# A four-layer graph network on one core: the adjacency's split product replaced by a plain float32 one, loops written out

## The chip, the cores and the metric

The kernel runs on one core of a Trainium2 chip. The metric is the device time of one execution in microseconds (us), lower is better. TensorE multiplies, VectorE (DVE), ScalarE (ACT) and GpSimd (POOL) work on vectors, SyncE (SP) issues transfers.

## The reference

Four layers work on x (4096 x 128) with one adjacency adj (4096 x 4096, float32, some 9 entries a row not zero). Each adds its result to x, and takes `h = relu(layernorm(x))` as its input.

```python
# layer 0, GCN: both sides scaled by the degree
adj_hat = adj + I;  d = 1 / sqrt(sum(adj_hat, axis=1))
x = x + relu((adj_hat * d[:, None] * d[None, :]) @ (h @ W0) + b0)
# layer 1, attention
logits = adj * (f1[:, None] + f2[None, :])
coefs = softmax(leaky_relu(logits, 0.01) - 1e9 * (adj <= 0), axis=1)
x = x + coefs @ h
# layer 2, GCN
x = x + relu((d2[:, None] * adj_hat * d2[None, :]) @ h @ W2)
# layer 3, hyperbolic
u = h_add(h_mul(h, embed), embed_bias)
neigh = exp_map_zero(adj @ log_map_zero(u))
x = x + h_add(h_mul(concat(h, neigh), layer), layer_bias)
```

f1 and f2 come from a second input of 4096 x 256 and small weights. Layers 0, 2 and 3 each hold one product adj @ (4096 x 128) in float32. For these each tile of adj must stand with its columns on the partitions, so it has to be transposed first.

## The kernel before

**Tiling.** The 4096 rows are 32 tiles of 128, and four tiles are a block (8 blocks of 512 rows). SyncE brings adj block by block into `ring`, four quarters of 2 MB. A dense layer goes over its blocks, and in each over the 32 column tiles j. One such pair is a step; there are 256 in each of the layers 0, 2 and 3.

**A step.** TensorE turns the four 128 x 128 pieces of column tile j into the PSUM buffer TP (L464, in layer 0 L565; `turned` counts them). ScalarE copies TP to `hi` in the format float32r (L744, L705), VectorE then takes TP less `hi` into `lo` (L1055, L1011), and TensorE adds three products of 512 columns into OT: features hi by `hi`, features hi by `lo`, features lo by `hi` (L485 to L487, in layer 0 L588 to L590). The product of step k is issued behind the turns of step k + 3 (LAG is 3); TP, `hi` and `lo` have four buffers each. The features are split in the same way: YA in layers 0 and 2 (L963 and L967), YB in layer 3 (L1155, L1158, L1161).

**The identity.** In layers 0 and 2 a block's own features are added by products with an identity: in the last step of a block eight products of 128 columns, one of the high and one of the low half for each of the four tiles (L585, L482). In layer 2 they read copies, `stage_hi` and `stage_lo`, that VectorE makes in each block (L977, L978).

**Layer 0** has two halves. In the first, while adj arrives and its rows are summed for the degrees, the blocks 1 to 7 take the columns below their diagonal (112 steps), and ScalarE keeps the partial sums (`keep_part`). In the second every block takes the rest (144 steps). Its code is straight.

**Layer 1** (`attend`) goes over 32 row tiles. Per tile and half row (2048 columns) ScalarE makes the bend (L715), GpSimd adds f2B (L1352), and VectorE does three operations on the half row: scale by adj (L1235), mask (L1242), add and row maximum (L1246). ScalarE takes exp (L864); TensorE turns the result (L611), ScalarE copies it (L873), and TensorE multiplies it with H in plain float32 (L626). Between these VectorE finishes a block's rows and makes the features of layer 2 (`take_attention`, `norm_steps`).

**Layers 2 and 3** are `gcn_pass(1)` and `gcn_pass(2)`. Behind a block's last product the stages of its rows follow at fixed steps j of the next blocks, on each engine's own queue: `weigh` at step 5, `turn_h` at 18, `embed_h` at 20, `take_pq` at 22, tanh at 28, and so on, with small operations on GpSimd in between (`post2`, `post3`). The product of layer 3 that uses the features of the last block (step 28 of its block 0) must wait until all stages of layer 2's last block are done; ScalarE and VectorE finish them in one go there.

**Order and loops.** Every engine has one queue in program order, with semaphores between them; there is no scheduler. `blocks_loop` writes the first pair of blocks (or eight attention tiles) out and runs the other three in a hardware loop, in attention and in layers 2 and 3. In a loop the semaphore targets are computed in registers, and `settle` adds a tiny operation (L651, L926, L1302) to carry such a wait. The setup before layer 0 has plain float32 products of 512 columns (L456).

Of the kernel before, what the change touches and what calls it, by code (L numbers as in the profile page):

```python
# [17 lines left out]
F32 = mybir.dt.float32  # L18
# [6 lines left out]
P = 128  # L25
# [15 lines left out]
TAKE_SUMS, STAGE, WEIGH = 3, 4, 5  # L41
# [28 lines left out]
def build(nc, x_d, adj_d, w0_d, b0_d, in2_d, w1_d, w2_d, b2_d, w3_d, b3_d, wg2_d, emb_d, lay_d, eb_d, lb_d, out_d):  # L70
    ctx = ExitStack()
    with ctx:
# [9 lines left out]
        YA = [sb("YA_hi", [P, TILES, F], F32R), sb("YA_lo", [P, TILES, F], F32R)]  # L82
# [21 lines left out]
        stage_hi = sb("stage_hi", [P, R4, F], F32R)  # L104
        stage_lo = sb("stage_lo", [P, R4, F], F32R)
# [6 lines left out]
        idr = sb("idr", [P, P], F32R)  # L112
# [58 lines left out]
        hi = sb("hi", [P, BUFS, ROWS], F32R)  # L171
        lo = sb("lo", [P, BUFS, ROWS], F32R)
# [6 lines left out]
        YB = [sb("YB_hi", [P, TILES, F], F32R), sb("YB_lo", [P, TILES, F], F32R)]  # L179
# [18 lines left out]
        ident_r = sem("ident_r")  # L198
# [27 lines left out]
        yhi_ready = sem("yhi_ready")  # L226
        y_ready = sem("y_ready")
        turned = sem("turned")
        hi_done = sem("hi_done")
        lo_done = sem("lo_done")  # L230
        spent = sem("spent")
        staged = sem("staged")
# [40 lines left out]
        y3_scaled = sem("y3_scaled")  # L273
# [75 lines left out]
        def _(sp):  # L349
# [4 lines left out]
            def load_pass(base, after):  # L354


                for c in range(QUARTERS):
                    after(c)
                    load(0, c)
                with sp.Fori(1, BLOCKS) as s:  # L360
# [46 lines left out]
            with sp.Fori(1, TILES // 2) as u:  # L407
# [21 lines left out]
        def _(pe):  # L429
# [37 lines left out]

            def product(p, s, e, j, first_block):
                y_hi, y_lo = FEATURES[p]
# [99 lines left out]
            def product0(k, r, j):  # L569
# [10 lines left out]
                pe.wait_ge(lo_done, k + 1)  # L580
                y_hi, y_lo = YA
                if r >= BELOW and j == j2 - 1:
                    for i in range(R4):
                        for y in YA:
                            pe.matmul(OT[r % 2][:, i * P:(i + 1) * P], y[:, b * R4 + i, :], idr[:, :], start=False,  # L585
                                      stop=False, skip_group_check=True)
                a_hi, a_lo = hi[:, k % BUFS, :], lo[:, k % BUFS, :]
                pe.matmul(OT[r % 2][:, :], y_hi[:, j, :], a_hi, start=(j == j1), stop=False)  # L588
                pe.matmul(OT[r % 2][:, :], y_hi[:, j, :], a_lo, start=False, stop=False)  # L589
                pe.matmul(OT[r % 2][:, :], y_lo[:, j, :], a_hi, start=False, stop=(j == j2 - 1)).then_inc(spent, 1)  # L590

            pe.wait_ge(ident_r, 1)
# [56 lines left out]
        def _(act):  # L649
# [7 lines left out]
            act.activation(idr[:, :], idf[:, :], ACT.Copy).then_inc(ident_r, 1)  # L657
# [41 lines left out]
            def split_hi0(k):  # L699
# [5 lines left out]
                act.activation(hi[:, k % BUFS, :], TP[k % BUFS][:, :], ACT.Copy).then_inc(hi_done, 1)  # L705
# [13 lines left out]
            for s in range(1, BLOCKS):  # L719
                r = run_of_block(s)  # L720
                for c in range(QUARTERS):
                    for i in range(QT):
                        if i < column_blocks_below(s, c):
                            split_hi0(RUN_START[r] + c * QT + i)
# [7 lines left out]
            for k in range(RUN_START[BELOW], STEPS):  # L732
                split_hi0(k)
# [3 lines left out]
            def split_hi(p, s, j, first):  # L737

                act.wait_ge(turned, s * TILES + (p * STEPS + j + 1))
# [4 lines left out]
                act.activation(hi[:, j % BUFS, :], TP[j % BUFS][:, :], ACT.Copy).then_inc(hi_done, 1)  # L744
# [87 lines left out]
            def gcn_pass(p):  # L832
# [6 lines left out]
                def body(q, first):  # L839
                    for k in range(2 * TILES):  # L840
                        e, j = divmod(k, TILES)
                        split_hi(p, q * 2 + e, j, first and e == 0)
# [81 lines left out]
        def _(dve):  # L924
# [31 lines left out]
            def ln_relu(prep, s, b):  # L956
# [5 lines left out]
                else:  # L962
                    dve.tensor_scalar(tiles_of(YA[0], s), yw[:, :, :], 0.0, None, ALU.max).then_inc(yhi_ready, 1)  # L963

            def ln_lo(prep, s):
                dve.wait_ge(yhi_ready, s + (prep // 2 * BLOCKS + 1))
                dve.scalar_tensor_tensor(out=tiles_of(YA[1], s), in0=yw[:, :, :], scalar=0.0,  # L967
                                         in1=tiles_of(YA[0], s).bitcast(F32), op0=ALU.max, op1=ALU.subtract)\
                   .then_inc(y_ready, 1)
# [3 lines left out]

            def stage(p, s):

                dve.wait_ge(spent, s * TILES + p * STEPS)
                dve.tensor_scalar(stage_hi[:, :, :], tiles_of(YA[0], s).bitcast(F32), 1.0, None, ALU.mult)  # L977
# [534 lines left out]
```

## Time and profile before

| what | us |
|---|---|
| runs: median (lowest to highest, 3 runs) | 1826.15 (1825.89 to 1828.66) |
| profiled execution, first to last instruction (span) | 1823.1 |
| setup and first half of layer 0 | 0 to 240 |
| second half of layer 0 | 240 to 420 |
| attention | 420 to 1123 |
| layer 2 | 1123 to 1454 |
| layer 3 | 1454 to 1784 |
| last block's chain and output | 1784 to 1823 |

The page gives the profiled execution's span and no time of its own beyond it; the median of the runs is 3.05 us longer. Busy times are shares of what an engine executes; TensorE's records are pipelined, so the distance from one start to the next tells the pace, and not the duration. Weight loads (PEld) overlap with products.

### The profile page before, as it was taken

What the parts mean: (1) busy time and instruction counts of PE and PEld (TensorE: products, weight loads), DVE (VectorE), ACT (ScalarE), POOL (GpSimd) and SP (SyncE); (2) the same over time, 40 slices, a digit from 0 to 9 for tenths busy, and PEclk for the clock granted to TensorE, in tenths of its full rate; (3) what the DMA queues carried; (4) which work ended last, traced back from release to release, by engine and by line L of the source; (5) the groups of instructions that cost most, each with busy time, mean ns of one, the idle gap of its engine ahead of it and who ended that gap; (6) DMA issues with size and microseconds to landing.
All of it is one profiled execution on the core that took longest, in us unless ns stands there. A gap on an engine that the chain in (4) does not pass through costs nothing.

```text
span 1823.1 us, 28306 instructions
## 1 busy us (share of the span) xinstructions
PE 1396.5 (77%) x8966; PEld 1212.0 (66%) x8966; DVE 1459.2 (80%) x2102; ACT 1035.8 (57%) x1884; POOL 777.3 (43%) x1421
## 2 busy tenths in 40 slices
PE   6378989992565556574746569999999978999991
PEld 3367878881565556564746568888888856888881
DVE  4899957878999999999999994667776754667662
ACT  3467754452655556474646455566666654666662
POOL 0111030005565464545454630056666563455545
PEclk9689999996788787787879789999999998999996
DMA  9998755560322313132223134655555553556630
GB/s 334 379 394 336 277 185 208 208 231 23 116 93 93 137 49 138 69 116 92 92 92 120 70 132 184 231 185 201 214 186 213 199 185 127 217 211 230 229 128 12
DMA packets 77229, 316.23 MB, mean 173 GB/s; under 512 B 3296, under 2 KB 12640, under 8 KB 73056
## 3 DMA queue, kind: packets, MB, share of 16 engines
q1 hardware_dynamic: 76432, 315.11, 46.7%
q8 instruction: 44, 0.72, 0.2%
q10 hardware_dynamic: 720, 0.13, 0.0%
q14 instruction: 33, 0.27, 0.0%
HBM read 313.13 MB, written 2.10 MB: 173 GB/s over the span
## 4 chain that ended last, share of the span: by engine, by line
PE 34%; DVE 28%; issue 18%; POOL 13%; DMA 3%; SPq 2%; POOLq 1%; ACT 1%; DVEq 0%; ACTq 0%
PE TP L464 7%; DVE R L1242 6%; PE TP L565 5%; DVE ring L1235 5%; POOL ps L1381 4%; DVE e_over L1235 4%; PE OT L485 4%; PE OT L487 3%; DVE yw L951 3%; PE OT L486 3%; PE OT L588 3%; PE OT L589 3%; DMA ring<-in_adj_dram 3%; PE OT L590 3%; POOL spare L1302 3%
## 5 line engine op out<-in xcount | busy, mean ns | idle before, releaser
L626 PE MATMUL OT<-H,ET 128*128 128x128 f32 x2048 | 316.3, 304 | 255.1 <-ACT ET L873 254.4
L1055 DVE TENSOR_TENSOR lo<-TP,hi 128x512 fp32r<-128x512 f32 x512 | 348.5, 688 | 181.6 <-ACT hi L744 179.1
L626 PEld LDWEIGHTS OT<-H,ET 128*128 128x128 f32 x2048 | 286.3, 216 | 272.6 <-ACT ET L873 268.7
L744 ACT ACTIVATE hi<-TP 128x512 fp32r<-128x512 f32 x512 | 300.5, 595 | 207.0 <-PE TP L464 205.7
L464 PE MATMUL TP<-idf,ring 128*128 128x128 f32 x2048 | 306.7, 272 | 0.0
L464 PEld LDWEIGHTS TP<-idf,ring 128*128 128x128 f32 x2048 | 254.2, 140 | 66.9 <-issue 0.4
L705 ACT ACTIVATE hi<-TP 128x512 fp32r<-128x512 f32 x256 | 151.7, 597 | 144.4 <-PE TP L565 137.6
L1011 DVE TENSOR_TENSOR lo<-TP,hi 128x512 fp32r<-128x512 f32 x256 | 172.6, 687 | 62.1 <-ACT hi L705 58.6
L1352 POOL TENSOR_TENSOR ring<-ring,f2B 128x2048 f32<-128x2048 f32 x32 | 166.7, 5229 | 102.9 <-ACT ring L715 102.9
L565 PE MATMUL TP<-idf,ring 128*128 128x128 f32 x1024 | 159.6, 281 | 22.2 <-DMA ring<-in_adj_dram 22.2
L565 PEld LDWEIGHTS TP<-idf,ring 128*128 128x128 f32 x1024 | 132.0, 145 | 60.4 <-DMA ring<-in_adj_dram 16.9
L873 ACT ACTIVATE ET<-TP 128x512 f32<-128x512 f32 x256 | 142.9, 592 | 23.9 <-PE TP L611 22.2
L1302 POOL TENSOR_TENSOR spare<-half 128x1 f32<-128x1 f32 x398 | 87.3, 219 | 143.6 <-ACT sink L752 112.9
L588 PE MATMUL OT<-hi,YA_hi 128*128 128x512 f32 x256 | 125.8, 491 | 28.7 <-DVE lo L1011 11.1
L485 PE MATMUL OT<-hi,YB_hi 128*128 128x512 f32 x256 | 122.9, 480 | 22.0 <-DVE YB_lo L1161 21.3
L1352 POOL TENSOR_TENSOR e_over<-e_over,f2B 128x2048 f32<-128x2048 f32 x16 | 96.0, 6024 | 75.4 <-ACT e_over L715 75.4
L485 PE MATMUL OT<-hi,YA_hi 128*128 128x512 f32 x256 | 122.0, 476 | 4.3 <-DVE lo L1055 4.3
L1242 DVE TENSOR_SCALAR R<-ring 128x2048 f32<-128x2048 f32 x64 | 121.3, 1895 | 0.0
L1235 DVE SCALAR_TENSOR_TENSOR ring<-ring,f 128x2048 f32<-128x2048 f32 x32 | 110.7, 3458 | 1.4 <-issue 1.0
L864 ACT ACTIVATE ring<-ring,negm 128x2048 f32<-128x2048 f32 x32 | 64.1, 2002 | 78.9 <-DVE negm L1252 78.9
L951 DVE TENSOR_SCALAR yw<-xw,mv,rs 128x128 f32<-128x128 f32 x128 | 92.5, 767 | 17.2 <-POOL rs L1323 17.1
L1323 POOL TENSOR_TENSOR rs<-ve,nhalf 128x4 f32<-128x4 f32 x16 | 16.4, 1027 | 207.1 <-DVE ve L945 205.5
(193 smaller groups left out, 3147.0 us busy)
## 6 DMA issues: line engine op xcount, KB each, us to landing
ring<-in_adj_dram SPq DMA_DIRECT2D x144, 2048.0 KB, 8.0
ring<-in_adj_dram SPq DMA_DIRECT2D x4, 1024.0 KB, 5.2
H<-in_L_gnn_inlayer_dram SPq DMA_DIRECT2D x2, 1024.0 KB, 8.4
e_beside<-in_L_gnn_inlayer_dram SPq DMA_DIRECT2D x2, 1024.0 KB, 13.1
out_dram<-X SPq DMA_DIRECT2D x8, 256.0 KB, 6.6
W<-in_L_gnn_W_dram ACTq DMA_DIRECT2D x1, 128.0 KB, 2.7
W<-in_L_gnn_W_dram SPq DMA_DIRECT2D x1, 64.0 KB, 11.9
W<-in_L_gnn_weight_dram SPq DMA_DIRECT2D x1, 64.0 KB, 11.1
```

Source lines behind the costliest of these rows:

```text
L464: mm = pe.transpose(TP[j % BUFS][:, r * P:(r + 1) * P], quarter[c][:, r, (j % QT) * P:(j % QT + 1) * P], idf[:, :])
L485: pe.matmul(OT[e][:, :], y_hi[:, j, :], a_hi, start=(j == 0), stop=False)
L565: mm = pe.transpose(TP[k % BUFS][:, i * P:(i + 1) * P], quarter[slot][:, i, (j % QT) * P:(j % QT + 1) * P], idf[:, :])
L588: pe.matmul(OT[r % 2][:, :], y_hi[:, j, :], a_hi, start=(j == j1), stop=False)
L626: mm = pe.matmul(OT[i // R4][:, r * P:(r + 1) * P], ET[:, g % BUFS, k, :], H[:, g * R4 + k, :], start=(g == 0 and k == 0), stop=(g == GROU ...
L705: act.activation(hi[:, k % BUFS, :], TP[k % BUFS][:, :], ACT.Copy).then_inc(hi_done, 1)
L744: act.activation(hi[:, j % BUFS, :], TP[j % BUFS][:, :], ACT.Copy).then_inc(hi_done, 1)
L1011: dve.tensor_tensor(lo[:, k % BUFS, :], TP[k % BUFS][:, :], hi[:, k % BUFS, :].bitcast(F32), ALU.subtract).then_inc(lo_done, 1)
L1055: dve.tensor_tensor(lo[:, j % BUFS, :], TP[j % BUFS][:, :], hi[:, j % BUFS, :].bitcast(F32), ALU.subtract).then_inc(lo_done, 1)
L1235: dve.scalar_tensor_tensor(out=lg[:, half_of], in0=lg[:, half_of], scalar=f1[:, bass.ds(t, 1)], in1=a[:, half_of], op0=ALU.add, op1=ALU.mult)
L1242: dve.tensor_scalar(R[:, :], a[:, half_of], 0.0, MASKED, ALU.is_le, ALU.mult).then_inc(biased, 1)
L1352: pool.tensor_tensor(LG[i % 4][:, half_of], LG[i % 4][:, half_of], f2B[:, half_of], ALU.add)\
```

## The change

- Turned tiles are copied once, without a split, into `at` (float32): even tiles by ScalarE, odd ones by VectorE. Each copy waits for the turns and for the buffer's last product. VectorE no longer waits for ScalarE there.
- The three products become one plain float32 product of 512 columns. The features YA and YB are one float32 tensor each; the operations for their low halves and the separate high half go.
- The identity products read YA and the float32 identity `idf`: four instead of eight. The copies `stage_hi` and `stage_lo` go.
- Every hardware loop is written out, on all five engines, so all semaphore targets are constants.
- Tensors keep their sizes: `at` and `beyond` lie where `hi` and `lo` were, `spare_y` where the stage was. YA and YB take half of the space.

```diff
-        YA = [sb("YA_hi", [P, TILES, F], F32R), sb("YA_lo", [P, TILES, F], F32R)]
+        YA = sb("YA", [P, TILES, F])
...
         def blocks_loop(eng, body):
 
-            body(0, True)
-            with eng.Fori(1, BLOCKS // 2) as q:
-                body(q, False)
+            for q in range(BLOCKS // 2):
+                body(q, q == 0)
...
+            def copied(k):
+
+                if k % 2:
+                    pe.wait_ge(copied_dve, k // 2 + 1)
+                else:
+                    pe.wait_ge(copied_act, k // 2 + 1)
...
-                pe.wait_ge(lo_done, s * TILES + (p * STEPS + j + 1))
+                copied(s * TILES + p * STEPS + j)
                 if p == 1 and j == TILES - 1:
-                    pe.wait_ge(staged, s + 1)
                     for r in range(R4):
-                        for part in (stage_hi, stage_lo):
-                            pe.matmul(OT[e][:, r * P:(r + 1) * P], part[:, r, :], idr[:, :], start=False, stop=False,
-                                      skip_group_check=True)
-                a_hi, a_lo = hi[:, j % BUFS, :], lo[:, j % BUFS, :]
-                pe.matmul(OT[e][:, :], y_hi[:, j, :], a_hi, start=(j == 0), stop=False)
-                pe.matmul(OT[e][:, :], y_hi[:, j, :], a_lo, start=False, stop=False)
-                pe.matmul(OT[e][:, :], y_lo[:, j, :], a_hi, start=False, stop=(j == TILES - 1)).then_inc(spent, 1)
+                        pe.matmul(OT[e][:, r * P:(r + 1) * P], y[:, s * R4 + r, :], idf[:, :], start=False, stop=False,
+                                  skip_group_check=True)
+                pe.matmul(OT[e][:, :], y[:, j, :], at[:, j % BUFS, :], start=(j == 0), stop=(j == TILES - 1))\
+                  .then_inc(spent, 1)
...
-            def split_lo(p, s, j):
-
-                dve.wait_ge(hi_done, s * TILES + (p * STEPS + j + 1))
-                dve.tensor_tensor(lo[:, j % BUFS, :], TP[j % BUFS][:, :], hi[:, j % BUFS, :].bitcast(F32),
-                                  ALU.subtract).then_inc(lo_done, 1)
+            def copy(p, s, j, first):
+
+                if j % 2 == 0:
+                    return
+                dve.wait_ge(turned, s * TILES + (p * STEPS + j + 1))
+                if first and j < BUFS and p == 1:
+                    dve.wait_ge(et_used, ESTEPS)
+                else:
+                    dve.wait_ge(spent, s * TILES + (p * STEPS + j - BUFS + 1))
+                dve.tensor_copy(at[:, j % BUFS, :], TP[j % BUFS][:, :]).then_inc(copied_dve, 1)
...
-                    dve.tensor_tensor(tw[:, :, :], hv[:, :, :], per_row(sc1[:, :]), ALU.mult).then_inc(y3_scaled, 1)
-                if j == 1:
-                    dve.wait_ge(y3_scaled, s + 1)
-                    dve.tensor_scalar(tiles_of(YB[0], s), tw[:, :, :], 1.0, None, ALU.mult).then_inc(yhi_ready, 1)
-                if j == 2:
-                    dve.wait_ge(yhi_ready, s + (2 * BLOCKS + 1))
-                    dve.tensor_tensor(tiles_of(YB[1], s), tw[:, :, :], tiles_of(YB[0], s).bitcast(F32),
-                                      ALU.subtract).then_inc(y_ready, 1)
+                    dve.tensor_tensor(tiles_of(YB, s), hv[:, :, :], per_row(sc1[:, :]), ALU.mult).then_inc(y_ready, 1)
```

Layer 0's `product0`, `split_hi0` and `split_lo0` change in the same way, and so does the making of YA (`ln_relu` alone, without `ln_lo`).

TensorE's queue in layer 2, a step in the middle of a block, before (TP holds the turned pieces):

```order
L464 MATMUL TP<-idf,ring 128x128 x4
L477 REGISTER_ALU
L485 MATMUL OT<-hi,YA_hi 128x512 [waits lo_done]
L486 MATMUL OT<-lo,YA_hi 128x512
L487 MATMUL OT<-hi,YA_lo 128x512
L464 MATMUL TP<-idf,ring 128x128 x4
```

and after:

```order
L457 MATMUL TP<-idf,ring 128x128 x4
L482 MATMUL OT<-at,YA 128x512 [waits copied_act]
L457 MATMUL TP<-idf,ring 128x128 x4
L482 MATMUL OT<-at,YA 128x512 [waits copied_dve]
L457 MATMUL TP<-idf,ring 128x128 x4
```

Three products and the register operation for their wait have become one product, which waits for ScalarE and VectorE by turns.

VectorE's queue in layers 2 and 3, where a block's features YB for layer 3 are made (tw is a scratch tile), before:

```order
L1055 TENSOR_TENSOR lo<-TP,hi 128x512 [waits hi_done]
L1155 TENSOR_TENSOR tw<-hv,sc 128x512 [waits s_ready]
L1054 REGISTER_ALU
L1055 TENSOR_TENSOR lo<-TP,hi 128x512 [waits hi_done]
L1158 ISA [waits y3_scaled]
L1158 TENSOR_SCALAR YB_hi<-tw 128x512
L1054 REGISTER_ALU
L1055 TENSOR_TENSOR lo<-TP,hi 128x512 [waits hi_done]
L1161 REGISTER_ALU [waits yhi_ready]
L1161 TENSOR_TENSOR YB_lo<-tw,YB_hi 128x512
```

and after:

```order
L955 TENSOR_SCALAR hw<-yw 128x512 [waits normed]
L1044 COPY at<-TP 128x512 [waits spent,turned]
L1141 TENSOR_TENSOR YB<-hv,sc 128x512 [waits s_ready]
L1044 COPY at<-TP 128x512 [waits spent,turned] x3
L1118 ISA sink,dot<-pq,eB 128x128 [waits pq_ready]
```

The features come out of one operation in place of three, and a copy stands there for every second step, with waits of its own for TensorE.

## Rows read from the trace of the kernel before

**Rows 1.** The page, first line: span and instructions.
```profile
span 1823.1 us, 28306 instructions
```

**Rows 2.** By stage: PE, PEld, DVE, ACT, POOL busy (count), PE clock, DMA share, GB/s.
```profile
118.00:240.00 122.00, 109.96 (x642) 91.11 (x643) 110.48 (x203) 91.84 (x166) 17.28 (x38) 0.96 0.85 320
240.00:420.00 180.00, 177.56 (x1112) 150.80 (x1111) 133.74 (x282) 87.91 (x144) 19.05 (x10) 0.98 0.52 190
420.00:1123.00 703.00, 412.62 (x3081) 394.94 (x3082) 673.95 (x501) 382.11 (x493) 366.44 (x83) 0.80 0.27 102
1123.00:1454.00 331.00, 323.78 (x2008) 272.07 (x2007) 236.84 (x525) 205.83 (x487) 171.80 (x603) 1.00 0.55 200
1454.00:1784.00 330.00, 307.48 (x1859) 258.25 (x1857) 212.93 (x394) 204.12 (x468) 169.04 (x575) 0.97 0.51 186
```

**Rows 3.** Timeline, TensorE, layer 3, one step: start, duration, line, operation.
```profile
1601.27 0.60 PE L464 MATMUL TP<-idf,ring 128*128 128x128 f32 x4
1601.63 0.48 PE L485 MATMUL OT<-hi,YB_hi 128*128 128x512 f32 x1
...
1602.41 0.60 PE L464 MATMUL TP<-idf,ring 128*128 128x128 f32 x4
```

**Rows 4.** Timeline, the setup's plain float32 product of 512 columns, twice two records.
```profile
29.73 1.98 PE L456 MATMUL OT<-in2T,u3B 128*128 128x512 f32 x4 [0.88 <-ACT in2T L672]
30.27 0.19 PEld L456 LDWEIGHTS OT<-in2T,u3B 128*128 128x128 f32 x1 [0.24 <-issue]
...
31.12 0.14 PEld L449 LDWEIGHTS TP<-idf,e_beside 128*128 128x128 f32 x1 [0.24 <-issue]
```

**Rows 5.** Timeline, TensorE, end of attention: turns, then plain float32 products.
```profile
1109.18 0.60 PE L611 MATMUL TP<-idf,ring 128*128 128x128 f32 x4
1109.62 1.06 PE L626 MATMUL OT<-H,ET 128*128 128x128 f32 x8
1110.51 0.60 PE L611 MATMUL TP<-idf,e_over 128*128 128x128 f32 x4
```

**Rows 6.** Timeline, TensorE, layer 0, first half: first turns of blocks 4 and 5.
```profile
118.14 1.12 PE L565 MATMUL TP<-idf,ring 128*128 128x128 f32 x4 [1.89 <-DMA ring<-in_adj_dram]
...
140.87 0.66 PE L565 MATMUL TP<-idf,ring 128*128 128x128 f32 x4 [0.79 <-DMA ring<-in_adj_dram]
```

**Rows 7.** Waits of TensorE in layer 2: who for whom, us, times, longest.
```profile
PE OT L485 <- DVE lo L1055: 4.3, 7, 0.8
PE PP L511 <- DVE hw L961: 2.9, 6, 0.5
```

**Rows 8.** Timeline, VectorE, three rows of one cycle of four attention tiles.
```profile
661.01 6.51 DVE L1246 CUSTOM_DVE_ANT_0 e_over<-e_over,R 128x2048 f32<-128x2048 f32 x1
...
684.88 2.34 DVE L1246 CUSTOM_DVE_ANT_0 e_over<-e_over,R,mx 128x2048 f32<-128x2048 f32 x1
...
687.46 0.69 DVE L967 SCALAR_TENSOR_TENSOR YA_lo<-yw,YA_hi 128x512 f32 x1
```

**Rows 9.** Chain that ended last: the same attention tile, first, second and fourth cycle.
```profile
516.09 2.35 DVE e_beside L1235
...
602.02 2.35 DVE e_beside L1235
...
774.36 2.35 DVE e_beside L1235
```

**Rows 10.** Timeline, TensorE: layer 3 begins; it resumes after its long stop.
```profile
1454.41 0.60 PE L464 MATMUL TP<-idf,ring 128*128 128x128 f32 x4
...
1512.88 0.80 PE L485 MATMUL OT<-hi,YB_hi 128*128 128x512 f32 x1 [21.32 <-DVE YB_lo L1161]
```

**Rows 11.** Timeline, GpSimd and VectorE: on the way to those features.
```profile
1491.24 0.20 POOL L1381 TENSOR_TENSOR ps<-ps,th 128x4 f32<-128x4 f32 x1
...
1511.67 0.43 DVE L1158 TENSOR_SCALAR YB_hi<-tw 128x512 fp32r<-128x512 f32 x1
```

**Rows 12.** Waits in layer 0's first half put down to no other engine.
```profile
PE OT L588 <- issue: 7.7, 1, 7.7
```

More of the change, by code:

```diff
@@ L359, in load_pass @@
                     load(0, c)
-                with sp.Fori(1, BLOCKS) as s:
+                for s in range(1, BLOCKS):
                     for c in range(QUARTERS):
@@ L406, in _ @@
                 sp.dma_start(ring[:, e, :], adj_d[e * P:(e + 1) * P, :]).then_inc(adj_in[e], 16)
-            with sp.Fori(1, TILES // 2) as u:
+            for u in range(1, TILES // 2):
                 for e in range(2):
@@ L579, in product0 @@
                     pe.wait_ge(y_ready, j // R4 + 1)
-                pe.wait_ge(lo_done, k + 1)
-                y_hi, y_lo = YA
+                copied(k)
                 if r >= BELOW and j == j2 - 1:
                     for i in range(R4):
[L584 to L592, printed above, removed]
+                        pe.matmul(OT[r % 2][:, i * P:(i + 1) * P], YA[:, b * R4 + i, :], idf[:, :], start=False,
+                                  stop=False, skip_group_check=True)
+                pe.matmul(OT[r % 2][:, :], YA[:, j, :], at[:, k % BUFS, :], start=(j == j1), stop=(j == j2 - 1))\
+                  .then_inc(spent, 1)
             pe.wait_ge(consts_in, 16 * CONST_DMAS)
@@ L697, in row_sum, with copy0 @@
                     ins.then_inc(summed_act, 1)
-            def split_hi0(k):
+            def copy0(k):
+                if k % 2:
+                    return
                 act.wait_ge(turned, k + 1)
@@ L732, in _ @@
             for k in range(RUN_START[BELOW], STEPS):
-                split_hi0(k)
+                copy0(k)
                 if k == RUN_START[BELOW] + LAG:
                     keep_part(BELOW - 1)
-            def split_hi(p, s, j, first):
+            def copy(p, s, j, first):
+                if j % 2:
+                    return
                 act.wait_ge(turned, s * TILES + (p * STEPS + j + 1))
@@ L841, in body @@
                         e, j = divmod(k, TILES)
-                        split_hi(p, q * 2 + e, j, first and e == 0)
+                        copy(p, q * 2 + e, j, first and e == 0)
                         if not first:
@@ L1104, in norm_steps @@
                     ln_relu(prep, s, s if b is None else b)
-                if j == 8 and prep == 2:
-                    ln_lo(prep, s)
             def post2(s, j):
@@ L1186, in body @@
                         e, j = divmod(k, TILES)
-                        split_lo(p, q * 2 + e, j)
-                        if p == 1 and j == STAGE:
-                            stage(p, q * 2 + e)
+                        copy(p, q * 2 + e, j, first and e == 0)
                         if not first:
@@ L1327, in root @@
                     pool.tensor_tensor(rs[:, :], ps[:, 0, :], cols_of(d2, s), ALU.mult).then_inc(rstd_ready, 1)
-            with pool.Fori(0, BLOCKS) as s:
+            for s in range(0, BLOCKS):
                 pool.wait_ge(var_ready, s + 1)
@@ L1355, in _ @@
             add_f2(0, 0)
-            with pool.Fori(0, BLOCKS) as s:
+            for s in range(0, BLOCKS):
                 root(1, s)
@@ L1362, in _ @@
             root(2, 0)
-            with pool.Fori(1, BLOCKS - 1) as s:
+            for s in range(1, BLOCKS - 1):
                 for i in range(R4, 2 * R4):
@@ L1480, in _ @@
             pool.wait_ge(y2_done, 2)
-            with pool.Fori(0, BLOCKS) as s:
+            for s in range(0, BLOCKS):
                 post2(s)
             pool.wait_ge(nh2_kept, BLOCKS)
-            with pool.Fori(0, BLOCKS) as s:
+            for s in range(0, BLOCKS):
                 post3(s)
```

62 lines of the change are left out of this document (25 added, 37 removed).

## The prediction

> **What bounds the kernel now.** I read the times by stage first. The span is 1823.1 us [rows 1], and the runs' median of 1826.15 us lies 3.05 us above it, which I take as fixed. In [rows 2] the reader is to see three kinds of stage. In the second half of layer 0 (240 to 420 us), in layer 2 (1123 to 1454) and in layer 3 (1454 to 1784) TensorE is busy for 177.6 of 180, 323.8 of 331 and 307.5 of 330 us, while VectorE, ScalarE and the transfers all have air. In attention (420 to 1123) VectorE has the 674 of 703 us and TensorE 413. The first half of layer 0 is mixed: transfers up to about 118 us, then TensorE at 110 of 122 us.
>
> Next I read one step of a dense layer. It is four turns of the adjacency (128 x 128 each, into PSUM) and one product of a feature tile with 512 columns. From [rows 3], the turns take 0.36 us until the first product starts (1601.63 less 1601.27), the three products take 0.78 us, and the next turns start at 1602.41: 1.14 us a step. No idle time is printed on these rows, so TensorE itself sets the step. The splitting on ScalarE and VectorE runs beside it.
>
> **The product.** The change removes three products of 512 columns per step (0.78 us) and puts in one plain float32 product. The setup of this kernel has such products, of the same operand kinds and of 512 columns. One of them is two records in the trace: the four records of [rows 4] are two products. The weight load of the third begins at 30.27, and that of the next transposes, after the fourth, at 31.12: 0.85 us for one product, at the full granted clock. That is more than the 0.78 us of the three it replaces. The split's passes are that cheap, so dropping the split loses on TensorE.
>
> What stands ahead of it is not free of doubt. Before the split products the turns take 0.36 us [rows 3]; at the end of attention, where plain float32 products follow plain turns, they take 0.44 us (1109.62 less 1109.18), and eight half products of 128 columns take 0.89 us, 1.33 us for the same number of columns [rows 5]. So a step costs 0.36 + 0.85 = 1.21 us at least and 1.33 us at most. I take 0.44 + 0.85 = 1.29 us, because [rows 5] is the same sequence of kinds as the new one, and the larger product needs a quarter of the weight loads. The step grows by 0.15 us, with 0.07 and 0.19 as ends.
>
> **Layer 0, second half.** 144 steps by 0.15 us: +22 us. The identity products stay eight short records (four of each half before, four plain ones in two records each now), so they move nothing.
>
> **Layer 0, first half.** The first three blocks wait for transfers. Block 4 begins at 118.14 and block 5 at 140.87, the latter after a wait for a transfer [rows 6]; block 4's 16 longer steps (2.4 us) fit in about that. Blocks 5 to 7 have 72 steps: +10.8 us. TensorE has 12 us of idle time in this stretch [rows 2], part of it waits for VectorE, which now has half the copies and no second half of the features to make. I let half of that idle time absorb growth: +5 us.
>
> **Layer 2.** 256 steps by 0.15 us: +38 us. TensorE waited 4.3 us for the low halves and 2.9 us for hw [rows 7]. A tile's copy is now one operation on one engine, not two in a row, and the steps are longer, so half of these waits should go: +35 us. VectorE's two staging copies per block fall away beside TensorE and are worth nothing.
>
> **Attention.** Nothing of its arithmetic changes. VectorE loses the operation for the low half of the features, 0.69 us [rows 8]; seven of the eight lie where VectorE sets the pace: -4.8 us. Writing the loops out removes register work. The trace has both forms: the cycle of four tiles in the straight code takes 85.93 us (516.09 to 602.02), and the two cycles after it, which lie in the loop and hold one branch back, take 86.17 us each (602.02 to 774.36) [rows 9]. That is 0.24 us a cycle, six cycles: -1.4 us. Together -6 us.
>
> **Layer 3.** It begins at 1454.41 and stops until 1512.88 for the features of the last block: 58.5 us [rows 10]. Steps set the first part of this: tanh is placed at step 28, and GpSimd takes its result at 1491.24 [rows 11]. 28 steps by 0.15 us make that 4.2 us later. The rest is a chain of small GpSimd operations, of the same length, and at its end two of the three VectorE operations go (1512.88 less 1511.67, 1.2 us, [rows 10, 11]). The stop therefore ends 3 us later after the layer's begin. Behind it, 228 products by 0.15 us add 34 us: +37 us.
>
> **The end.** The last block's chain after 1784 us runs on GpSimd, VectorE and ScalarE. The constants in place of register waits could take up to a microsecond off; I count nothing.
>
> **The sum.** 22 + 5 + 35 - 6 + 37 = +93 us. The span goes from 1823.1 to about 1916 us, and the time to 1826.15 + 93 = **1919 us**. What changes between 0.2% faster and 0.2% slower (3.7 us) is about what a measurement of this kernel can't tell from no change.
>
> **Rivals.**
> Late copies (slower still). Odd tiles now hang on VectorE's queue alone, which also waits there for GpSimd's results. A copy behind such a wait stops TensorE once it is later than the three steps of lead. Against it: TensorE's waits for VectorE in layer 2 were 0.8 us at the longest, with both engines in series [rows 7], and VectorE loses load. If each of 16 blocks lost two steps of 1.29 us: +41, 1960 us.
>
> Straight code is fetched late (slower still). Layers 2 and 3 and attention are now a long line of code. In layer 0, which was already straight, TensorE once stopped 7.7 us for nothing the profile names [rows 12], when the transfers had nearly all of the DMA time. Against it: in the second half of layer 0 the code is as straight, the DMA share is 0.52, as in layers 2 and 3 (0.55 and 0.51), and TensorE is busy for 177.6 of 180 us [rows 2]. One such stop in each of 16 blocks would be +123: 2042 us.
>
> The plain product is cheaper than I read it (faster). If its two records followed each other in the time of split ones (0.78 / 3 = 0.26 us), the step would be 0.44 + 0.52 = 0.96 us and 700 steps would save 126 us: about 1695 us. [Rows 4 and 5] speak against it in two places.
>
> Branches back are dear (less slow). The loops of attention, layer 2 and layer 3 branch back three times each, on every engine. If each of the nine cost TensorE or VectorE as much as the longest stop without a name, 7.7 us [rows 12], writing them out would give back 69 us: 1850 us. Against it: the second and the fourth cycle of attention, with a branch back between them, are 0.24 us a cycle longer than the straight one [rows 9]. The Trainium skill (Runtime: NRT & Kernel Launch, section Instruction fetch mechanics) says that a taken branch to code outside the window makes the sequencer fetch it before it goes on, and that kernels prefer full unrolling for that. The trace agrees in sign, and in size shows a fraction of a microsecond.
>
> Attention breaks up (not slower, the other side). GpSimd's 64 additions of f2B each lengthen a VectorE operation: 6.51 us against 2.34 us for the same kind [rows 8], 4.2 us a time, 269 us in all. If the shorter VectorE queue moved the additions beside operations that don't collide, each would give back 4.2 us. From 23 of the 64 on the kernel is no slower than before; with half of them it takes 1919 - 134 = 1785 us. Against it: the cycle is the same to 0.3 us in every iteration [rows 9], straight or looped, so VectorE has no gap in which an addition could hide, and 0.69 us less work in a cycle opens none. The Trainium skill (SBUF — State Buffer, section Who interferes with whom) has the two engines share a port pair that the first to start holds for its whole instruction; the 6.51 us agree with that.
>
> **How the numbers follow.** Forecast 0.76, late copies 0.10, late fetch 0.06, dear branches 0.02, cheap product 0.03, attention 0.03. The forecast's own spread is that of the step: 700 steps at 1.33 us give 28 us more (1947), at 1.21 us 56 us less (1863), and the low end I hold unlikely, as [rows 5] show the longer turns. With the nearer late-copy cases the range is 1885 to 1950 us. Faster 0.06 (the last two), same 0.01, which I take from the forecast, slower 0.93.
>
> **What will show it.** In the changed trace: two records per product and a step of 1.29 us in layers 2 and 3 (1.14 before) would show the main term right; 1.21 or 1.33 us would show which turns apply. The attention cycle should be 85.2 us. Layer 3's stop should end 61.5 us after the layer's begin. VectorE and ScalarE should be clearly less busy in layers 0, 2 and 3 with no gain from it. Stops of TensorE for copied tiles, or long idle times named to nothing in the layers now written out, would make the forecast too low; a product of clearly under 0.8 us would make it wrong in sign.

## The result and the profile after

The changed kernel takes 1913.12 us (median of 4 runs, 1912.43 to 1914.84), the kernel before 1826.53 us (1825.89 to 1828.66). The ratio is 1.0475 with a 95% interval of 1.0460 to 1.0489: +86.6 us. The forecast was 1919 us, +93.

The page of the changed kernel: its first lines, the chain by engine (what ended last, as shares of the span), and five of the costliest groups (line, engine, operation, out<-in, count; busy us, mean ns of one; idle time before and its releaser).

```profile
span 1910.8 us, 22369 instructions
## 1 busy us (share of the span) xinstructions
PE 1506.9 (79%) x8198; PEld 1061.3 (56%) x8198; DVE 1205.0 (63%) x1610; ACT 826.8 (43%) x1451; POOL 791.6 (41%) x1367
...
PE 55%; DVE 34%; POOL 4%; DMA 2%; SPq 2%; issue 1%; ACT 0%; POOLq 0%; ACTq 0%; DVEq 0%
...
L1044 DVE COPY at<-TP 128x512 f32<-128x512 f32 x256 | 177.1, 692 | 442.2 <-PE TP L457 442.2
...
L738 ACT ACTIVATE at<-TP 128x512 f32<-128x512 f32 x256 | 152.8, 597 | 422.5 <-PE TP L457 422.5
...
L581 PE MATMUL OT<-at,YA 128*128 128x512 f32 x512 | 268.0, 606 | 17.7 <-issue 6.0
L482 PE MATMUL OT<-at,YB 128*128 128x512 f32 x512 | 263.3, 597 | 18.6 <-DVE YB L1141 18.6
L482 PE MATMUL OT<-at,YA 128*128 128x512 f32 x512 | 262.1, 594 | 0.0
```

Each product is two records of about 0.6 us that overlap. Both engines that copy are idle for over 420 us in the two last layers because TensorE has turned no tile for them yet, and TensorE never waits for a copy there (0.0 us of idle time before layer 2's products, and before layer 3's only the 18.6 us for the features). This is one step of layer 3, for [rows 3]:

```profile
1600.90 0.60 PE L457 MATMUL TP<-idf,ring 128*128 128x128 f32 x4
1601.34 1.02 PE L482 MATMUL OT<-at,YB 128*128 128x512 f32 x2
1602.20 0.60 PE L457 MATMUL TP<-idf,ring 128*128 128x128 f32 x4
```

Turns 0.44 us (1601.34 less 1600.90), product 0.86 us, 1.30 us a step, against 1.14 us. Layer 0's second half, attention and layer 2, for [rows 2] (same columns):

```profile
240.00:444.00 204.00, 198.89 (x969) 123.01 (x968) 89.95 (x210) 48.64 (x77) 22.07 (x11) 1.00 0.47 173
444.00:1144.50 700.50, 408.63 (x3081) 391.52 (x3081) 670.39 (x440) 376.47 (x444) 394.42 (x77) 0.79 0.28 102
1144.50:1513.00 368.50, 368.50 (x1790) 230.33 (x1789) 151.56 (x366) 143.05 (x370) 170.71 (x601) 1.00 0.48 183
```

In layer 2 TensorE is busy for every microsecond, while VectorE falls from 237 to 152 us and ScalarE from 206 to 143. In attention, the middle row, hardly anything moves.

Both traces have the same marks, so the growth can be read stretch by stretch (start times in us):

| mark | before | after | growth since the mark above | forecast |
|---|---|---|---|---|
| layer 0, last turns ahead of its second half | 234.59 | 239.42 | +4.8 | +5 |
| layer 0, last product | 418.63 | 443.07 | +19.6 | +22 |
| layer 2, first turns | 1122.93 | 1144.52 | -2.9 | -6 |
| layer 3, first product | 1454.77 | 1506.96 | +30.6 | +35 |
| layer 3, first product after the long stop | 1512.88 | 1565.13 | +0.1 | +3 |
| last block's first weight product | 1784.62 | 1874.19 | +37.3 | +34 |
| end of the span | 1823.1 | 1910.8 | -1.9 | 0 |

Sum: +87.7 us of span, where the medians give +86.6. The prediction took the 3.05 us between span and median as fixed; the changed kernel's profiled execution took 1912.60 us, 1.8 us over its span, so part of the 3.05 was scatter between executions.

### The profile page after: what moved, and what is told of

It is laid out like the page before. It is cut to its first block, busy times and chain, and to the rows that moved or that the text cites. A ratio compares the mean times of both kernels' runs of the same rounds, so it can differ in the third digit from the quotient of the medians.

```text
span 1910.8 us, 22369 instructions
## 1 busy us (share of the span) xinstructions
PE 1506.9 (79%) x8198; PEld 1061.3 (56%) x8198; DVE 1205.0 (63%) x1610; ACT 826.8 (43%) x1451; POOL 791.6 (41%) x1367
## 4 chain that ended last, share of the span: by engine, by line
PE 55%; DVE 34%; POOL 4%; DMA 2%; SPq 2%; issue 1%; ACT 0%; POOLq 0%; ACTq 0%; DVEq 0%
PE OT L482 23%; PE TP L457 12%; PE OT L581 11%; DVE ring L1212 7%; DVE R L1219 6%; PE TP L561 6%; DVE yw L945 4%; DVE ring L1223 4%; DVE e_beside L1223 4%; DVE e_over L1212 3%; DMA ring<-in_adj_dram 2%; DVE e_beside L1212 2%; POOL ps L1302 1%; SPq L344 1%; DVE e_over L1223 1%
## 5 line engine op out<-in xcount | busy, mean ns | idle before, releaser
L1044 DVE COPY at<-TP 128x512 f32<-128x512 f32 x256 | 177.1, 692 | 442.2 <-PE TP L457 442.2
L738 ACT ACTIVATE at<-TP 128x512 f32<-128x512 f32 x256 | 152.8, 597 | 422.5 <-PE TP L457 422.5
L581 PE MATMUL OT<-at,YA 128*128 128x512 f32 x512 | 268.0, 606 | 17.7 <-issue 6.0
L482 PE MATMUL OT<-at,YB 128*128 128x512 f32 x512 | 263.3, 597 | 18.6 <-DVE YB L1141 18.6
L482 PE MATMUL OT<-at,YA 128*128 128x512 f32 x512 | 262.1, 594 | 0.0
L1329 POOL TENSOR_TENSOR ring<-ring,f2B 128x2048 f32<-128x2048 f32 x32 | 186.2, 5840 | 90.5 <-ACT ring L707 90.5
L997 DVE COPY at<-TP 128x512 f32<-128x512 f32 x128 | 88.4, 691 | 163.6 <-PE TP L561 158.8
L697 ACT ACTIVATE at<-TP 128x512 f32<-128x512 f32 x128 | 76.0, 596 | 238.1 <-PE TP L561 232.5
L1212 DVE SCALAR_TENSOR_TENSOR ring<-ring,f 128x2048 f32<-128x2048 f32 x32 | 137.8, 4305 | 0.0
L945 DVE TENSOR_SCALAR yw<-xw,mv,rs 128x128 f32<-128x128 f32 x128 | 113.1, 932 | 7.6 <-POOL rs L1300 4.8
L1329 POOL TENSOR_TENSOR e_over<-e_over,f2B 128x2048 f32<-128x2048 f32 x16 | 99.9, 6268 | 35.1 <-ACT e_over L707 35.1
L1309 POOL TENSOR_TENSOR ps<-ve,nhalf 128x4 f32<-128x4 f32 x8 | 8.1, 1009 | 215.2 <-DVE ve L939 215.2
```

The lines of the kernel that those rows point to most:

```text
L482: pe.matmul(OT[e][:, :], y[:, j, :], at[:, j % BUFS, :], start=(j == 0), stop=(j == TILES - 1))\
L581: pe.matmul(OT[r % 2][:, :], YA[:, j, :], at[:, k % BUFS, :], start=(j == j1), stop=(j == j2 - 1))\
L738: act.activation(at[:, j % BUFS, :], TP[j % BUFS][:, :], ACT.Copy).then_inc(copied_act, 1)
L945: ins = dve.tensor_scalar(yw[:, r, :], xw[:, r, :], mv[:, r, 0:1], rs[:, r:r + 1], ALU.subtract, ALU.mult)
L1044: dve.tensor_copy(at[:, j % BUFS, :], TP[j % BUFS][:, :]).then_inc(copied_dve, 1)
L1212: dve.scalar_tensor_tensor(out=lg[:, half_of], in0=lg[:, half_of], scalar=f1[:, bass.ds(t, 1)], in1=a[:, half_of], op0=ALU.add, op1=ALU.mult)
```

## The experiments

**Is it the loops, the place of the copies, or the work of the split?** My theory: all of the loss is TensorE's own time for the plain product, and the other parts of the change are worth a few microseconds at most. Its rivals put the cost into the written-out code or into late copies. Four kernels take the parts separately. The first keeps the split and only writes the loops out:

```diff
-            body(0, True)
-            with eng.Fori(1, BLOCKS // 2) as q:
-                body(q, False)
+            for q in range(BLOCKS // 2):
+                body(q, q == 0)
```

> The kernel before (split copies, three float32r products a step, staging) with only its hardware loops written out. Theory: the loops cost a fraction of a microsecond at each branch back and nothing in the rest, since TensorE's or VectorE's own work sets the pace: the six cycles of attention start every 85.2 to 85.9 us in place of 85.93 to 86.17, and the whole is 1 to 5 us faster, 1822 to 1825.5. Rival 1, the branches back were dear in all passes: 10 us or more faster, below 1816. Rival 2, straight code is fetched late: slower than 1830, with idle time marked issue on TensorE.

Measured: 1817.87 us, ratio 0.9953 (0.9939 to 0.9967). Faster by half a per cent, and by more than I expected (9.0 us by the medians, 5.9 by the spans), between the theory's range and its rival's. By the marks: attention -2.5, layer 2 -2.9, layer 3 -0.8, end -0.7, layer 0 +0.9. The attention cycle takes 85.70 us on average against 86.14 in the loop (five cycles each). Most of the waits for the low halves went. These are their rows in the whole kernel, before and here:

```profile
PE OT L485 <- DVE lo L1055: 5.0, 8, 0.8
```

```profile
PE OT L484 <- DVE lo L1054: 1.4, 6, 0.3
```

The same rewriting in reverse, on the changed kernel: hardware loops on every engine but TensorE.

```diff
-            for q in range(BLOCKS // 2):
-                body(q, q == 0)
+            if eng is nc.tensor:
+                for q in range(BLOCKS // 2):
+                    body(q, q == 0)
+                return
+            body(0, True)
+            with eng.Fori(1, BLOCKS // 2) as q:
+                body(q, False)
```

> [...] Theory: the change is slower by its product alone, so the loops bring back 1 to 4 us of cost: 1914 to 1917. Rival, the written-out code is what made the changed kernel slow: 1880 or less.

Measured: 1919.3 us, ratio 1.0513 (1.0499 to 1.0527), 6.2 us over the changed kernel. Again more than expected, and nowhere near 1880: the written-out code is no part of the loss, it hides a little of it. Of the 6.5 us between the traces 5.8 arise before layer 2 begins (1150.3 against 1144.5); behind that, TensorE's stretches differ by some half a microsecond at most.

Next, every copy on ScalarE (TensorE's wait is shown; ScalarE now copies the odd tiles too, and VectorE none):

```diff
-                if k % 2:
-                    pe.wait_ge(copied_dve, k // 2 + 1)
-                else:
-                    pe.wait_ge(copied_act, k // 2 + 1)
+                pe.wait_ge(copied_act, k + 1)
```

> The changed kernel with every copy of a turned tile on ScalarE, none on VectorE. Theory: TensorE's step (turns 0.44 and plain product 0.86 us) sets the pace and a copy has 5 buffers or so of lead, so the place of the copies is worth nothing: 1908 to 1918, and a step in layer 3 stays at 1.29 to 1.30 us. Rival, VectorE's share of the copies came late in the changed kernel: 1900 or less. Other rival, ScalarE alone can't keep up: over 1925 with TensorE waiting for ScalarE's copies.

Measured: 1911.87 us, ratio 1.0471 (1.0455 to 1.0487): as the changed kernel. So the prediction's late copies play no part here.

Last of the four, the split's work on the turned tiles put back beside the plain product: ScalarE copies each (as above), VectorE subtracts each into a buffer that nobody reads, and TensorE waits for the subtraction. The features' low halves and the staging stay out.

```diff
-                dve.tensor_copy(at[:, j % BUFS, :], TP[j % BUFS][:, :]).then_inc(copied_dve, 1)
+                dve.wait_ge(copied_act, s * TILES + (p * STEPS + j + 1))
+                dve.tensor_tensor(beyond[:, j % BUFS, :], TP[j % BUFS][:, :], at[:, j % BUFS, :],
+                                  ALU.subtract).then_inc(copied_dve, 1)
```

> The changed kernel with the engines' work of the split put back: ScalarE copies every tile, VectorE then subtracts every tile into a buffer that nobody reads, and TensorE waits for that as in the kernel before, but multiplies the one plain float32 product. Theory: all of the loss is TensorE's, and what the freed ScalarE and VectorE gave back is the waits in layer 2 (7.2 us before) and about 3 us at layer 3's stop: 1915 to 1925. Rival, the freed engines gave back more (the attention stage or layer 0): over 1935. Rival, they gave back nothing at all: 1913 within 2.

Measured: 1925.14 us, ratio 1.0545 (1.0529 to 1.0561), 12.0 us over the changed kernel. The size was just over the upper edge of what I expected (1925), and the place was not what I had said. Layer 0's first half ends at 247.34 (239.42 in the changed kernel) and its last product comes 10.7 us later, and that difference stays 11 to 12 us to the end: layer 2 takes 362.9 us against 362.4. The waits between 118 and 300 us:

```profile
PE OT L578 <- DVE beyond L984: 11.7, 5, 3.9
PE TP L558 <- DMA ring<-in_adj_dram: 1.9, 1, 1.9
```

So what the change takes off VectorE and ScalarE for the turned tiles is worth 10.7 us in layer 0, 7.9 of them in the first half, where VectorE also sums the rows, and next to nothing in layers 2 and 3.

**Does the product itself set the time?** Two kernels make the product shorter and leave everything else. First the kernel before without its third product:

```diff
-                pe.matmul(OT[e][:, :], y_hi[:, j, :], a_lo, start=False, stop=False)
-                pe.matmul(OT[e][:, :], y_lo[:, j, :], a_hi, start=False, stop=(j == TILES - 1)).then_inc(spent, 1)
+                pe.matmul(OT[e][:, :], y_hi[:, j, :], a_lo, start=False, stop=(j == TILES - 1)).then_inc(spent, 1)
```

> The kernel before with the third float32r product of every step (low part of the features times high part of the adjacency) left out, all else kept, copies and subtractions too: that part of each sum is missing. Theory: TensorE's products set the pace of layers 2 and 3 and of layer 0's second half, and one float32r product of 512 columns is worth 0.235 us: a step in layer 3 falls from 1.14 to about 0.90 us, layers 2 and 3 lose 50 to 60 us each, layer 0's second half 15 to 30: 1677 to 1712. Rival, VectorE's subtractions and norms (237 of 331 us busy in layer 2) or the loads take over at once: over 1740.

Measured: 1765.09 us, ratio 0.9665 (0.9650 to 0.9680). 61 us faster, where I had expected 115 to 150: the rival holds for layers 2 and 3. TensorE's waits for the low halves in the whole kernel (us, times, longest), then one step, and one stop, on TensorE, with VectorE behind that stop:

```profile
PE OT L485 <- DVE lo L1053: 52.2, 50, 2.2
```

```profile
1640.07 0.60 PE L464 MATMUL TP<-idf,ring 128*128 128x128 f32 x4
...
1640.98 0.60 PE L464 MATMUL TP<-idf,ring 128*128 128x128 f32 x4
...
1644.15 0.50 PE L485 MATMUL OT<-hi,YB_hi 128*128 128x512 f32 x1 [1.66 <-DVE lo L1053]
```

```profile
1642.81 0.69 DVE L1165 TENSOR_TENSOR hv<-H,sc 128x512 f32<-128x512 f32 x1 [2.59 <-POOL spare L1300]
1643.41 0.68 DVE L1053 TENSOR_TENSOR lo<-TP,hi 128x512 fp32r<-128x512 f32 x1
1644.02 0.68 DVE L1167 TENSOR_TENSOR tw<-pq,sc 128x512 f32<-128x512 f32 x1
```

The step is 0.91 us (1640.98 less 1640.07), as expected. But VectorE stands 2.59 us waiting for GpSimd with the next subtraction queued behind, and afterwards alternates 0.68 us of block work with 0.68 us of subtraction, which is slower than 0.91 us a tile. TensorE waits 52.2 us in 50 places for a low half (5.0 us in 8 places before). Layer 2 shrinks from 331.8 to 322.0 us only; layer 0 shrinks by 34.6 us (its last product at 384.0).

Then the changed kernel with one float32r product in place of the plain one (the identity of the eight short products changes its format too):

```diff
-        YA = sb("YA", [P, TILES, F])
+        YA = sb("YA", [P, TILES, F], F32R)
...
-        at = sb("at", [P, BUFS, ROWS])
+        at = sb("at", [P, BUFS, ROWS], F32R)
...
-        YB = sb("YB", [P, TILES, F])
+        YB = sb("YB", [P, TILES, F], F32R)
```

> The changed kernel with its type alone changed: adjacency copy, features and the identity of the residual product are float32r, so the low halves of both factors are left out and each step has one float32r product in place of one plain float32 product; same copies on the same engines, same waits, same number of products. Theory: the plain product's own 0.86 us is all of the loss, and in float32r it is about 0.25 us: a step of turns 0.44 and product 0.25 takes 0.65 to 0.75 us in layer 3; layers 2 and 3 lose 110 to 150 us each and layer 0 50 to 80: 1535 to 1640. Rival, the copies or the loads of the changed kernel would have set a pace of about 1.1 us themselves: over 1800.

Measured: 1633.63 us, ratio to the kernel before 0.8949 (0.8934 to 0.8964), 279 us below the changed kernel. It beats both kernels, at the price of the low halves. Three rows of layer 3, and the waits of TensorE for the copies:

```profile
1439.77 0.60 PE L459 MATMUL TP<-idf,ring 128*128 128x128 f32 x4
1440.12 0.49 PE L484 MATMUL OT<-at,YB 128*128 128x512 f32 x1
1440.44 0.60 PE L459 MATMUL TP<-idf,ring 128*128 128x128 f32 x4
...
1457.54 0.51 PE L484 MATMUL OT<-at,YB 128*128 128x512 f32 x1 [3.65 <-DVE at L1048]
```

```profile
PE OT L484 <- DVE at L1048: 80.2, 33, 4.4
...
PE OT L484 <- ACT at L742: 19.4, 16, 2.3
```

Turns 0.35, product 0.32 us: a step of 0.67 us against 1.30 us, with the same copies. That settles the main question: nothing but the format changed, the copies take as long as before (0.68 us against 0.69 on VectorE, 0.60 on ScalarE), and 0.63 us a step went. And the late copies of my rival appear as soon as the product is too short to cover them. Could they be avoided by keeping copies off VectorE (this kernel with every copy on ScalarE)?

> As the run with one float32r product (low halves of both factors left out), but with every copy on ScalarE. There a step of TensorE took only 0.67 us and TensorE waited 80.2 us (33 times) for copies of VectorE, whose queue stood waiting for GpSimd's results with the copy behind them, and 19.4 us (16 times) for ScalarE's. Theory, the late copies of the prediction's rival now decide, because the short product no longer covers them: without VectorE's copies most of the 80 us go, 1560 to 1610. Rival, ScalarE alone can't keep up (0.60 us a copy of 0.67 a step, and its own waits for GpSimd): over 1635.

Measured: 1628.32 us, ratio 0.8910 (0.8895 to 0.8925), 5 us less; both expectations missed. TensorE's waits moved:

```profile
PE OT L481 <- ACT at L735: 65.0, 35, 3.6
PE TP L560 <- DMA ring<-in_adj_dram: 54.1, 7, 12.9
...
PE PP L506 <- DVE hw L952: 30.5, 7, 4.5
```

ScalarE's copies now come late instead of VectorE's, and the waits for hw rise from 2.5 to 30.5 us. I take it that the block's chain over GpSimd, VectorE and ScalarE now holds ScalarE's queue; no run shortens that chain, so how short it would have to be stays open.

**A version with all but the product.** The split kernel with loops written out, and the identity products reading the features directly:

```diff
-                    pe.wait_ge(staged, s + 1)
                     for r in range(R4):
-                        for part in (stage_hi, stage_lo):
-                            pe.matmul(OT[e][:, r * P:(r + 1) * P], part[:, r, :], idr[:, :], start=False, stop=False,
+                        for y in FEATURES[p]:
+                            pe.matmul(OT[e][:, r * P:(r + 1) * P], y[:, s * R4 + r, :], idr[:, :], start=False, stop=False,
                                       skip_group_check=True)
...
-                        if p == 1 and j == STAGE:
-                            stage(p, q * 2 + e)
```

> The kernel before with its loops written out (as in the first run) and the staging gone: TensorE reads the block's high and low features straight from their tiles for the identity products, VectorE's two copies a block and the wait for them go; split and three products stay. Theory: both good parts of the change without its product; staging lay off the path, so 0 to 2 us below the run with loops alone: 1815 to 1819. Rival, the staging cost VectorE time that TensorE waited for: 1812 or less.

Measured: 1818.57 us, ratio 0.9957 (0.9943 to 0.9970), the same as with the loops alone. Staging cost nothing that shows. With the full split this and the first kernel are the fastest here, 8 to 9 us below the kernel before.

**Why did attention give back only 2.9 us?** Its cycles did what was forecast (85.22 us). The rest lies behind the last maximum, after `negm`: 21.85 us before, 24.31 us after. The changed kernel there, TensorE's timeline and then its clock in two windows (TensorE's is the third number from the end of a row):

```profile
1119.16 0.60 PE L602 MATMUL TP<-idf,ring 128*128 128x128 f32 x4
1123.03 2.08 PE L617 MATMUL OT<-H,ET 128*128 128x128 f32 x8 [3.27 <-ACT ET L867]
1124.90 1.06 PE L602 MATMUL TP<-idf,ring 128*128 128x128 f32 x4
...
1129.44 0.60 PE L602 MATMUL TP<-idf,ring 128*128 128x128 f32 x4
...
1144.52 1.91 PE L457 MATMUL TP<-idf,ring 128*128 128x128 f32 x16
```

```profile
1123.00:1128.40 5.40, 5.37 (x25) 5.37 (x26) 0.00 (x0) 3.53 (x5) 0.00 (x0) 0.50 1.02 415
1129.50:1144.40 14.90, 14.90 (x136) 14.90 (x135) 0.00 (x0) 5.97 (x10) 0.00 (x0) 1.00 0.38 144
```

TensorE idles 3.27 us and then runs at 0.50 of its clock (1.2 GHz) until about 1129. In the kernel before it idled 1.53 us in this place and stayed at 1.00:

```profile
1103.90 1.16 PE L626 MATMUL OT<-H,ET 128*128 128x128 f32 x8 [1.53 <-ACT ET L873]
...
1122.93 1.91 PE L464 MATMUL TP<-idf,ring 128*128 128x128 f32 x16
```

From the end of the idle time to layer 2 it is 19.03 us before and 21.49 us after: 2.46 us, all of the difference. Why TensorE is ready earlier there I did not follow. To test whether the idle time is the cause I put unused products into it:

```diff
+                if t == TILES - 2 and g == 1:
+                    pe.wait_ge(u_copied, 1)
+                    for _ in range(28):
+                        pe.matmul(PP[:, 1, 0:P], idf[:, :], idf[:, :], start=True, stop=True)
                 pe.wait_ge(et_copied, t * GROUPS + (g + 1))
```

> The changed kernel with 28 more plain 128x128 products of the identity into an unused bank, whose result nobody reads, placed where TensorE idles 3.27 us at the end of the attention stage. Theory: the idle time is what let TensorE's clock fall there, and the half clock cost the 2.46 us by which the stretch from that wait to the first turn of layer 2 grew (19.03 us before, 21.49 us changed): with TensorE busy the stretch takes 19.0 to 19.3 us and no turn shows 1.06 us for four; in all 1910 to 1912.5. Rival, the fall has another cause (it comes whatever TensorE does there): the stretch stays at 21.5 us and the time at 1913.

Measured: 1913.86 us, ratio 1.0482 (1.0466 to 1.0499). The clock stayed up (18.63 us from the first attention product behind them, 1125.53, to the first turns at 1144.16), but the 28 took 6.42 us (two records each, 56 in the trace) and held TensorE 2.5 us too long, so the time lies above the range that I gave. With 14:

> As the run with 28 unused products at the end of attention, now with 14: there the 28 took 6.42 us (0.22 us each) in an idle stretch of 3.27 us, so they kept the clock up and gave the gain back by lasting longer. Theory: 14 take 3.1 us and fit; no group of four turns shows 1.06 us, and from the last maximum of VectorE (the start of negm) to the first turn of layer 2 it takes 21.9 us as in the kernel before, in place of 24.3: the whole 2.4 us faster than the changed kernel, 1909.5 to 1912. Rival, 14 leave a gap in which the clock falls all the same: 24.3 us again.

Measured: 1910.70 us (1909.38 to 1911.68), ratio 1.0462 (1.0447 to 1.0476), 2.4 us below the changed kernel. The two ratios' intervals overlap, so the traces decide; the 14 products are the row of 28 records:

```profile
1119.08 3.29 PE L617 MATMUL PP<-idf 128*128 128x128 f32 x28
1122.52 1.16 PE L621 MATMUL OT<-H,ET 128*128 128x128 f32 x8
1123.51 0.60 PE L602 MATMUL TP<-idf,ring 128*128 128x128 f32 x4
...
1141.55 1.91 PE L457 MATMUL TP<-idf,ring 128*128 128x128 f32 x16
```

From `negm` at 1119.69 to the first turns it is 21.86 us, as before the change, and the products behind the idle time run at their full pace. Without the idle time there is no fall. But the idle time alone is not enough for it: the float32r kernel with every copy on ScalarE stood idle just as long in this place, kept its clock and took 21.86 us too:

```profile
995.55 1.16 PE L617 MATMUL OT<-H,ET 128*128 128x128 f32 x8 [3.27 <-ACT ET L864]
```

```profile
995.50:1001.50 6.00, 5.92 (x51) 5.68 (x52) 0.00 (x0) 4.56 (x8) 0.00 (x0) 1.00 1.03 415
```

The changed kernel with every copy on ScalarE stood idle for 3.27 us as well, and took 23.20 us. What else decides whether the clock falls, and for how long, stays open.

## Why the prediction came out as it did

**The product and the step.** 0.85 us was forecast from the setup's product, 0.86 measured; 0.44 us of turns from the end of attention, 0.44 measured; a step of 1.29, 1.30 measured. The growth of 0.15 us a step was a little low: the traces give 0.16 (1.298 less 1.137), which is nearly all of the +37.3 in place of +34 in the last stretch (228 products by 0.161 is 36.7). The step in float32r shows that turns ahead of a plain product take 0.44 and ahead of a float32r product 0.35 us, so of the growth of a step about half (0.08 us) is such a transition and half the product (0.86 less 0.78).

**Layer 0's first half**: +5 forecast, +4.8 measured. The number is right by luck, because its terms were not the ones that I gave. I had growth of 13.2 us (2.4 and 10.8), of which transfers and idle time would absorb 8. TensorE's waits from 118 to 240 us, before (4.6 of the first row's 9.1 us lie behind the mark) and after:

```profile
PE OT L588 <- DVE lo L1011: 9.1, 3, 4.6
PE TP L565 <- DMA ring<-in_adj_dram: 2.7, 2, 1.9
PE OT L588 <- DVE YA_lo L967: 2.0, 1, 2.0
```

```profile
PE OT L581 <- DVE at L997: 1.4, 2, 1.2
```

With the split's work kept, the stretch grows by 12.8 us (247.34 less 234.59), with 6.5 us of waits for the subtraction in it. So 7.9 us came back with the lighter work of VectorE and ScalarE, a cause that I had named as only a part; 5.1 us of them are these waits (6.5 less 1.4). Of the waits for transfers behind block 4's first turns there were only the 0.79 us of [rows 6] to absorb.

**Layer 0's second half**: +22 forecast, +19.6 measured. With the split's work kept it is +22.3 (453.72 less 247.34, against 184.04 before). The difference of 2.7 us lies in the opening, which the sum left out. The third turns behind the mark start 9.5 us after it in the changed kernel, 12.2 us with the split's work kept and 12.6 us before. The waits in between are much alike (5.1, 5.2 and 6.6 us), but in the two others TensorE comes out of them at half its clock (four turns take 1.06 us in place of 0.60), in the changed kernel it does not.

**Attention**: -6 forecast, -2.9 measured; this step failed. Both terms inside the cycle hold together, though not singly: the low half was worth 0.48 us a cycle (85.70 less 85.22), not 0.69, and the loop 0.44 us, not 0.24. The step that failed is what the sum left out: the end of the stage, put at nothing, where TensorE's clock fell in a longer idle time: +2.46 us.

**Layer 2**: +35 forecast, +30.6 measured; the sum was mis-sized in the waits. I let half of the 7.2 us of waits go. All went, and not because of one copy in place of two, since they are absent (0.2 us) too with the split's work kept: 2.9 us go with the loops, and the rest with the longer step. The other terms, read from start to start over the stretch: 256 steps grow by 0.158 us, +40 us, and some 2.5 us go at the places where the products of a block's rows and of the identity stand among the steps. A group of eight of the former (L517 before, L513 after) takes 1.81 us ahead of the next turns before and 1.73 us after. These are plain float32 products, and now the steps beside them are too; that this is the reason is my reading of it, no run separates it.

**Layer 3's stop**: +3 forecast, +0.1 measured, and here a premise was wrong. I had the steps set the time at which GpSimd takes tanh's result, 1491.24. But GpSimd shows no idle time ahead of that row; ScalarE had tanh ready before it:

```profile
1490.10 0.20 ACT L781 ACTIVATE th<-nth 128x4 f32<-128x4 f32 x1
```

After the change GpSimd does wait for it:

```profile
1544.56 0.20 ACT L775 ACTIVATE th<-nth 128x4 f32<-128x4 f32 x1
1544.90 0.20 POOL L1358 TENSOR_TENSOR ps<-ps,th 128x4 f32<-128x4 f32 x1 [1.42 <-ACT th L775]
```

Counted from layer 3's first product, tanh starts 2.3 us later, not 4.2 us (1.1 us of waits went in these steps), and as 0.9 us of it was slack, GpSimd takes it 1.5 us later. The chain from there to the features takes 1.4 us less (20.23 against 21.64 us).

**The end**: nothing counted, -1.9 measured. The loops written out alone give -0.7; the rest was not tried.

**Rivals.** Late copies, late fetch and dear branches did not happen, and each was tried; the product measured 0.86 us, so it was no cheaper than read. The loops cost 6 to 9 us in all, not 69 and not the 1.4 that I had. In attention it is 0.44 us a cycle; no run separates the branch from the register work that goes with it. The Trainium skill (Runtime: NRT & Kernel Launch, section Instruction fetch mechanics) says that a taken branch to code outside the window waits for a fetch, and that kernels prefer full unrolling for that; the runs agree in sign. Attention did not break up: the eight additions of a cycle still lengthen VectorE's operations (62 of these take over 4 us in attention, before and after).

## What to carry to other kernels

Before giving up a split of float32 for its bookkeeping, find a plain float32 product in the kernel's own trace and compare it with the sum of the split's passes, and take the turns ahead of it with it: here 0.44 + 0.86 us replaced 0.36 + 0.78 us, 768 times. Work that is taken off engines which the bound engine doesn't wait for brings next to nothing; look in which stage it waits for them (here above all layer 0, 10.7 us). And once TensorE's part is made short, ask again who is next: leaving 0.24 us out of each of 768 steps brought 61 us and not 180, because VectorE's queue stands still for another engine with a copy behind it.

## What the hardware showed that I had not expected

In the changed kernel TensorE at full clock, idle for 3.27 us, came back at 0.50 of it and needed until some 6 us later to return to 1.00; in the kernel before, idle for 1.53 us, it kept 1.00. Filling the 3.27 us with products that nobody reads was worth 2.4 us of time. But one other kernel idled 3.27 us in the same place and kept 1.00, so such a gap is a risk and not a certain loss. And hardware loops cost this kernel 0.3 to 0.5% in all, 0.44 us for each cycle of four attention tiles.
